# Loads of x by halves around the second turn, a store ahead of the first turn, and gate matmuls dealt out among a slot's

### What does this kernel compute?

```python
xn = layernorm(x)                                   # x: [8, 4096, 2048]
a = tanh(xn @ Wa.T + ba); b = tanh(xn @ Wb.T + bb)  # 64 states
h_t = a_t * h_{t-1} + b_t                           # scan over the 4096 positions
attn = xn + h @ Wout.T + bout
scale = mean(abs(weight))                           # weight: [2048, 2048]
w = clip(round(weight / scale), -1, 1) * scale
y = x + attn + xn @ w.T + bias
```

### Which lines change?

The odd tile of the pair after next is loaded in two column halves, one before and one after the second turn of the loop; the even tile keeps its load at the head. The first turn now follows the store of the second tile's first half. Tiles 8 and 9 are loaded ahead of the loop, and taken in the order 8, 9. A whole tile is also issued as two half loads, so a place's counter rises by 32. The 16 gate matmuls, which stood together after slot 6, are put singly behind the matmuls of slots 6 and 7.

```diff
-ORD = list(range(8)) + [t for n in range(4, NP) for t in (2 * n + 1, 2 * n)]
+ORD = list(range(10)) + [t for n in range(5, NP) for t in (2 * n + 1, 2 * n)]
-            def load(t):
+            def load(t, lo=0, hi=D):
                 if t >= NSX:
                     sync.wait_ge(s_st[t % NSX], 32 * (t // NSX))
-                sync.dma_start(out=xs(t), in_=x_d[TT * t:TT * (t + 1), :]
-                               ).then_inc(s_x[t % NSX], 16)
+                for at in range(lo, hi, HD):
+                    sync.dma_start(out=xs(t, at, at + HD),
+                                   in_=x_d[TT * t:TT * (t + 1), at:at + HD]
+                                   ).then_inc(s_x[t % NSX], 16)
...
                 if t == 2:
+                    load(8)
                     turn(6)
             turn(7)
+            load(9)
             for p in range(2, NP):
                 m = p + 2
                 a, b = 2 * p, 2 * p + 1
-                if m < NP:
-                    load(2 * m + 1)
+                if 4 < m < NP:
                     load(2 * m)
                 store(a, 0, HD, unit_no(p, 3))
                 store(b, HD, D, unit_no(p, 9))
-                if m < NP:
-                    turn(2 * m + 1)
                 store(b, 0, HD, unit_no(p, 11))
                 if m < NP:
-                    turn(2 * m)
+                    turn(ORD[2 * m])
+                if m + 1 < NP:
+                    load(2 * m + 3, 0, HD)
+                if m < NP:
+                    turn(ORD[2 * m + 1])
+                if m + 1 < NP:
+                    load(2 * m + 3, HD, D)
                 if p + 1 < NP:
                     store(a, HD, D, unit_no(p, 13))
...
-            def slot(p, k):
+            def slot(p, k, g=None):
...
                                         skip_group_check=not fresh)
+                    if g is not None:
+                        gate_part(p + 1, g + c, g + c + 1)
...
                 for k in range(NSL):
-                    slot(p, k)
                     if n < NP and k == 6:
-                        gate(n)
+                        gate_ready(n)
+                        slot(p, k, 0)
+                    elif n < NP and k == 7:
+                        slot(p, k, HC)
+                    else:
+                        slot(p, k)
```

More of the change, by code:

```diff
@@ L459, in _ @@
                 elif n > 3:
-                    norm(a)
-                    resid(a)
+                    norm(ORD[2 * n + 1])
+                    resid(ORD[2 * n + 1])
                 gates(n)
@@ L471, in _ @@
                 elif 3 <= n < NP - 1:
-                    norm(b + 2)
-                    resid(b + 2)
+                    norm(ORD[2 * n + 2])
+                    resid(ORD[2 * n + 2])
         @block.vector
@@ L480, in stats @@
             def stats(t):
-                vector.wait_ge(s_x[t % NSX], 16 * (t // NSX + 1))
+                vector.wait_ge(s_x[t % NSX], 32 * (t // NSX + 1))
                 lo = (t % 2) * 24
@@ L670, in _ @@
                 if m < NP:
-                    stats(2 * m + 1)
+                    stats(ORD[2 * m])
                 take(p, 6)
@@ L674, in _ @@
                 if m < NP:
-                    stats(2 * m)
+                    stats(ORD[2 * m + 1])
                 take(p, 8)
@@ L705, in turn, with gate_ready @@
                 ins.then_inc(s_tr, 1)
-            def gate(n):
+            def gate_ready(n):
                 if n == 0:
@@ L717, in gate, with gate_part @@
                     tensor.wait_ge(s_tanh, n)
+            def gate_part(n, lo, hi):
                 two = xnT[:, (2 * n % 4) * D:(2 * n % 4 + 2) * D].rearrange(
                     "p (t w) -> p t w", t=2)
-                for c in range(NCH):
+                for c in range(lo, hi):
                     ins = tensor.matmul(pab[:, 0:2 * TT], wab[:, 128 * c:128 * (c + 1)],
@@ L723, in gate @@
                                         start=(c == 0), stop=(c == NCH - 1))
-                ins.then_inc(s_ab, 1)
+                if hi == NCH:
+                    ins.then_inc(s_ab, 1)
+            def gate(n):
+                gate_ready(n)
+                gate_part(n, 0, NCH)
             def plain_part(u, lo, hi):
```

### What does the profiler show before the change?

One profiled execution on the slowest core, in us unless ns is written; L12 is line 12 of the kernel. 1 busy time (PEld: TensorE's weight loads), 2 busy tenths in 40 slices (PEclk: granted clock), 3 DMA queues, 4 the chain that ended last, 5 costly groups with the idle time before them and its releaser, 6 DMA issues.

```text
span 532.4 us, 7915 instructions; the slowest of 8 cores (522.9 to 532.4 us)
## 1 busy us (share of the span) xinstructions
PE 464.9 (87%) x2259; PEld 219.9 (41%) x2259; DVE 337.3 (63%) x515; ACT 217.8 (41%) x206; POOL 149.7 (28%) x388
## 2 busy tenths in 40 slices
PE   0020599999989999899999999999999999989997
PEld 0010134445444445354545444454545454535443
DVE  3533389969857483939393947666676757483643
ACT  0577398472507062444433342616070717152000
POOL 0500137717214050605050413223232314060000
PEclk9999999999999999999999999999999999999999
DMA  7999980997855849484849495859667795944313
GB/s 243 337 332 344 324 219 2 194 238 160 145 192 154 242 122 237 128 238 140 233 155 220 158 164 190 198 195 195 201 183 213 140 257 138 253 118 124 119 40 119
DMA packets 80494, 101.24 MB, mean 190 GB/s; under 512 B 65538, under 2 KB 65538, under 8 KB 74434
## 3 DMA queue, kind: packets, MB, share of 16 engines
q1 hardware_dynamic: 79776, 99.63, 68.2%
q0 software_dynamic: 384, 1.05, 1.5%
q10 hardware_dynamic: 292, 0.05, 0.0%
HBM read 52.48 MB, written 33.55 MB: 162 GB/s over the span
## 4 chain that ended last, share of the span: by engine, by line
DMA 28%; PE 18%; POOLq 16%; SPq 13%; issue 7%; DVE 7%; ACT 5%; DVEq 3%; POOL 2%; ACTq 0%
DMA sx<-x 17%; PE pu L762 10%; SPq L287 7%; DMA wbuf<-wt 6%; DVE bst L484 6%; POOLq L890 5%; PE pu L734 5%; SPq L296 4%; POOLq L886 4%; ACT wbuf L373 3%; DMA xnT<-wbuf 3%; DMA y<-sx 2%; POOLq L880 2%; POOLq L899 2%; DVEq L486 2%
## 5 line engine op out<-in xcount | busy, mean ns | idle before, releaser
L500 DVE SCALAR_TENSOR_TENSOR sx<-pu,scl,sx 128x512 f32<-128x512 f32 x211 | 154.0, 747 | 85.7 <-PE pu L762 39.8
L762 PE MATMUL pu<-wbuf 128*128 128x512 f16 x896 | 204.6, 379 | 2.3 <-DVE sx L500 1.6
L762 PE MATMUL pu<-wbuf,xnT 128*128 128x512 f16 x672 | 154.2, 379 | 4.1 <-DVE sx L500 4.0
L762 PEld LDWEIGHTS pu<-wbuf 128*128 128x128 f16 x896 | 87.0, 98 | 107.1 <-issue 6.2
L484 DVE BATCH_NORM_STATS2 bst<-sx 128x6 f32<-128x512 f32 x128 | 78.9, 679 | 63.3 <-DMA sx<-x 63.3
L762 PEld LDWEIGHTS pu<-wbuf,xnT 128*128 128x128 f16 x672 | 65.3, 98 | 84.5 <-issue 6.5
L373 ACT ACTIVATE wbuf<-sx,nmr,yr 128x1024 f16<-128x1024 f32 x60 | 71.0, 1230 | 39.0 <-POOLq L899 31.7
L877 POOL TENSOR_SCALAR uu<-mv 128x1 f32<-128x1 f32 (+1 forms) x30 | 10.5, 349 | 236.2 <-DVE mv L488 210.5
L381 ACT ACTIVATE sx<-sx,nmr,p1r 128x2048 f32<-128x2048 f32 x32 | 66.6, 2092 | 2.7 <-ACT wbuf L373 0.4
L734 PE MATMUL pu<-wbuf,xnT 128*128 128x512 f16 x240 | 56.0, 380 | 0.9 <-DVE sx L500 0.9
L405 ACT ACTIVATE hD<-hs,inv 64x128 bf16<-64x128 f32 x14 | 5.6, 400 | 116.3 <-DVE hs L494 107.8
(11 more groups left out here) (65 smaller groups left out, 271.5 us busy)
## 6 DMA issues: line engine op xcount, KB each, us to landing
sx<-x SPq DMA_DIRECT2D x32, 1024.0 KB, 7.2
y<-sx SPq DMA_DIRECT2D x63, 512.0 KB, 4.8
wbuf<-wt SPq DMA_DIRECT2D x15, 1024.0 KB, 29.5
wbuf<-wt SPq DMA_DIRECT2D x2, 512.0 KB, 34.0
xnT<-wbuf SPq DMA_TRANSPOSE x60, 3.3
wab_s<-wab POOLq DMA_DIRECT2D x1, 512.0 KB, 13.4
y<-sx SPq DMA_DIRECT2D x2, 256.0 KB, 2.5
wocv<-wo POOLq DMA_DIRECT2D x1, 256.0 KB, 14.3
```

The source lines that it names most:

```text
L500: vector.scalar_tensor_tensor(out, bank(b), scl[:, :], out, OP.mult, OP.add).then_inc(s_ev, 1)
L762: ins = tensor.matmul(bank(b), left(p, lname, c), right(rname, c, h), start=(fresh and c == 0), stop=(state is None and c == HC - 1), skip ...
```

### What were the times without the change?

| of the page | |
|---|---|
| time of the profiled execution | 533.94 us |
| its span, slowest core (of all cores) | 532.4 us (522.9 to 532.4) |
| PE busy | 464.9 us, 87% |
| DVE busy | 337.3 us, 63% |
| ACT, POOL busy | 217.8 us, 41%; 149.7 us, 28% |
| queue of loads, stores and turns | 99.63 MB, 68.2% of 16 engines |
| load of a tile of x, from issue to landing (median) | 7.2 us |
| store of half a tile (median) | 4.8 us |

### What happened to the run time?

The edit cost 7.1% of the run time.

The changed kernel took 569.9 us (median; 567.0 to 571.58) where the kernel before took 531.94 beside it: a ratio of 1.071 (95% interval 1.0684 to 1.0735). The profiled execution took 570.9 us. In some runs the cores of one die show a lower granted clock and the time is longer; such runs are in the medians and not in the ratios.

A forecast was written before the change was run, and what follows sets the result against it. From about 145 us on TensorE was taken to set the time; core 0 would lose about 5 us, counted as 4 of 531.25 because the slowest core counts, giving 527 us, 8 in 10 within 523 to 531.

The forecast's parts named there:

- The ring: Behind VectorE's late evictions: load of x (6.99 us), statistics, two GpSimd normalization runs, a turn, next load; about one TensorE loop turn.
- The odd load: Odd tile's load of x, issued one loop turn earlier in halves, leaves the ring's head; first statistics should find their data.
- VectorE's waits for x: Statistics waiting for x to land, 56.5 us in 14 waits, shrink to a few; most of TensorE's 5.6 us go.
- The way to the other side: Sync queue waits for a store's landing, first turn for two evictions; ring grows some 4 us: about 545 us, chance 0.05.
- the first 145 us: The stretch before TensorE sets the time; claimed to stay unchanged, as does the end.
- The gates: Dealing out sixteen gate matmuls on TensorE gives nothing by itself: they take 1.75 us, 109 ns each, already without gaps.
- the sum: Core 0 loses about 5 us; since the slowest core counts, 4 us of 531.25 is taken off: 527 us.

### Why was the prediction wrong?

**The outcome's main cause.** The new order of the sync queue pushes the second turn back in every turn of the loop, and with it the store of tile a's upper half, on whose landing the next even load waits. On the slowest core the loop became a ring of 31.2 us per pair of tiles, where TensorE's own work is 27.7 and the kernel before had 28.1 (in the median of the eight cores 31.0 and 27.6). Two parts of the change do it, and each slows the loop by itself. One is the store of tile b's lower half put ahead of the first turn, so that the first turn waits for slot 11's eviction: added alone to the kernel before, it made 531.5 us into 551.97. The other is the half load put between the turns, which waits for that store to land: with the store put back behind the first turn and the half loads left, the kernel took 571.23 us, no gain. With the store back and both half loads behind the loop's last store, it took 536.65 us, so 33 of the 38 us are gone; with the store left ahead and only the half loads moved there, 559.97 us. That the landing of tile a's store closes the ring shows when that store alone is moved ahead of the second turn: 544.52 us, 25 of the 38 us back.

**The ring was mis-drawn: here the prediction went wrong first.** The prediction followed the kernel before's chain of waits from the odd tile's load, through two runs of GpSimd's chain and the second turn, and took the odd load out of it; so it expected a shorter ring. But a second path of nearly the same length lay beside it: the even tile's load, which waits for a store's landing. The chain of the kernel before shows this path in two of its twelve rounds, once with 28.6 us from one store of tile a to the next (397.42 to 426.00 in the sync queue):

```profile
397.42 5.73 DMA y<-sx
403.21 6.31 DMA sx<-x
...
416.50 5.39 DMA xnT<-wbuf
...
426.62 6.84 DMA sx<-x
...
452.78 6.50 DMA y<-sx
459.34 7.58 DMA sx<-x
```

In the chain after, this path is the whole ring: 6.6 us for the store to land, 6.1 for the load, 8.4 from the statistics to the eviction of slot 11, 0.5 for the store, 3.9 for the first turn to land, 1.3 for the norm, 3.2 for the second turn's issues, 0.7 for a half load. Taking a load out of one ring shortens the loop only if no other ring is as long.

**The odd load does not come a turn earlier: this step failed too.** The prediction read the move of the load from the head of a turn of the loop into the turn before as a gain of a whole turn, and expected VectorE's waits for x to shrink from 56.5 us to a few. In the queue's order the load's second half moved over one store, its first half over that store and the second turn. Before, the load of the whole tile went out at 286.58 us, 8.5 us after the first matmul of the pair then in the slots (278.07). After, its second half went out at 302.42, 10.9 us after that pair's first matmul (291.53), and the even load at 309.89, 18.4 us after it, where it had been 13.6. So the waits for x grew to 74.9 us on the slowest core; on the eight cores they were 6.0 to 56.5 us before and 70.0 to 75.8 after.

**The way to the other side was named and under-priced.** The prediction did say that the first turn would wait behind more evictions and that a landing would stand between the turns, so that the ring would grow by some 4 us a turn where the slack is about 1; it put about 545 us and 5% on it. The mechanism is the one measured, and so is the size per turn: 3.1 us on the slowest cores. The term that was mis-sized is the number of turns. It let only part of 13 turns stall TensorE, but a ring longer than TensorE's work is paid on every turn: ten turns at 3.1 us are 31 of the 38 us, and its own 4 less 1 us over 13 turns would have been 39.

The prediction also took the first 145 us as unchanged. On the core that ended last they were not: the loop's first store of tile a left at 179.37 us, not 172.13 as on the slowest core before, 7 us more. There the second pair's last norm waited 7.45 and 2.84 us for turns, and the hidden state behind it on ScalarE held TensorE for 6.4 us. In the median of the eight cores the loop started when it had before (170.3 and 170.1 us), so this belongs to that core. Early loads now stand before one of these turns; that the 7 us come from them was not tried by itself.

**The gates: nothing speaks against it.** Dealing them out was said to give nothing, since sixteen in a row already ran at 109 ns each. In the changed kernel a slot matmul and the gate matmul behind it together take 0.33 us, the sum of 216 and 109 ns, so nothing is saved. With the gates together again the changed kernel took 569.82 us; but there the ring sets the time, so this run alone would not show a small gain or loss on TensorE.

**TensorE, seen from its own side.** On the slowest core its waits from 126 us on went from 6.6 to 34.9 us, and its busy time from 464.9 to 471.6 us. The second part is mostly clock, which no term of the sum had. In three stretches (142 to 153, 320 to 324 and 463 to 467 us) the granted clock was 0.53, 0.57 and 0.57 in the mean and 0.50 in the middle; 0.50 is the lower of the clock's two levels (1.2 GHz), 1.00 the upper (2.4 GHz). Their busy times of 6.24, 3.99 and 4.00 us, times the missing share of the clock, make about 6 us, an estimate. One of them began behind a wait of 1.94 us, but two longer waits beside it brought no lower clock (start, us, what; idle before):

```profile
304.93 0.38 PE L777 MATMUL pu<-wbuf 128*128 128x512 f16 x1 [2.43 <-DMA xnT<-wbuf]
...
320.01 3.46 PE L777 MATMUL pu<-wbuf 128*128 128x512 f16 x8 [1.94 <-DVE sx L507]
...
323.63 1.89 PE L777 MATMUL pu<-wbuf 128*128 128x512 f16 x8
...
351.80 1.89 PE L777 MATMUL pu<-wbuf 128*128 128x512 f16 x8 [2.27 <-DVE sx L507]
```

Eight matmuls in 3.46 us are 433 ns each; in the slot after, and behind the wait of 2.27 us, eight took 1.89 us. Of the 21 waits only three brought a lower clock: it fell during one of 6.41 us, and within about 1 us after those of 1.94 and 1.96. Behind one of 3.11 us it did not fall. What makes the difference is open. The mean granted clock of the slowest core fell from 1.000 before to 0.985. The Trainium skill says in "TensorE: Matmul & The Clock Gate", Part 1, that the clock is at 1.2 GHz in the engine's idle state and at 2.4 GHz in the busy one; the trace agrees on the two levels.

**What stays open.** The best of these orders is still 1.0% slower than before (1.004 to 1.0166). Its loop has the order of before. It starts no later (167.4 against 170.1 us in the median of the cores) but takes 28.2 us a turn where the kernel before took 27.6. What differs is the tile of x in two loads, the dealt gates, whose waits stand one slot earlier, and the loads of tiles 8 and 9 ahead of the loop with their order; which of them costs the 5 us was not separated.

### To carry to other kernels

Before moving a transfer in an in-order queue, list for every entry what it waits for and what stands behind it: a wait for a landing, or for a late eviction, put ahead of a transfer that others need is a delay of all of them. Draw every ring through such a queue with its length, and read the chain of waits over all its rounds, for the second longest ring becomes the limit when the first is cut; and multiply what it exceeds the busy engine's work by with the number of turns. Here two edits had to be undone together for 33 us: one of the two undone alone gave nothing, the other 10 us.

### What was not expected of the hardware?

A wait of TensorE of 1.94 us was followed by eight matmuls at half the clock, 1.57 us more, so that stall cost nearly twice its length; waits of 2.27, 2.43 and 3.11 us in the same trace were followed by matmuls at the full clock. And the transposing DMAs landed later: the median from issue to landing was 3.3 us before and 4.1 us after, on the slowest cores' traces, with the half loads and a store now issued around the turns. The Trainium skill's first page, "Trainium Kernel Development and Optimization", says under "Key Constraints" that the DMAs of all issuing queues run on the same 16 engines and interleave; the two medians fit that, though no run here varied the traffic alone.
